# The second rank half of eight factor units: added by an accumulating transfer issued from GpSimd in place of GpSimd additions

## The edit

The load of a unit 8 to 15 brings only its first half (ranks 0 to 3, 512 KB). GpSimd's addition of the second half is replaced, at the same place of its order, by a transfer issued from GpSimd that reads the second half from HBM and adds it to the first in SBUF. VectorE waits for this transfer's own semaphore.

```diff
+        added_in = [sem(f"added_in{i}") for i in range(KT)]
...
             for f in range(NF):
...
-                sp.dma_start(f_slot(f)[0], fac[f]).then_inc(f_arrival(f)[0], 16)
+                if f < KT:
+                    sp.dma_start(f_slot(f)[0], fac[f]).then_inc(f_arrival(f)[0], 16)
+                else:
+                    sp.dma_start(f_slot(f)[0][:, 0:D], fac[f][:, 0:D]).then_inc(f_arrival(f)[0], 16)
...
             def add_ranks(f):
 
                 po.wait_ge(*f_arrival(f))
-                if f > KT:
-
-                    po.wait_ge(f_pooled, f - KT)
-                s = f_slot(f)[0]
-                po.tensor_tensor(s[:, 0:D], s[:, 0:D], s[:, D:2 * D], ALU.add).then_inc(f_pooled, 1)
+                po.dma_start(f_slot(f)[0][:, 0:D], fac[f][:, D:2 * D], accum_op=ALU.add).then_inc(added_in[f - KT], 16)
...
             def add_twos(f):
 
-                dve.wait_ge(f_pooled, f - KT + 1)
+                dve.wait_ge(added_in[f - KT], 16)
```

More of the change, by code:

```diff
@@ L216, in build @@
         ffn_done, res_done, out_done = sem("ffn_done"), sem("res_done"), sem("out_done")
-        f_summed, f_pooled, f_done, f_abs = (
-            sem(n) for n in ("f_summed", "f_pooled", "f_done", "f_abs"))
+        f_summed, f_done, f_abs = (
+            sem(n) for n in ("f_summed", "f_done", "f_abs"))
         ftop_ready, fmax_ready, fmax_read, fs_ready, fhi_done, flo_done = (
```

## The program it belongs to

```python
def q(v):                                  # one scale for the whole tensor
    s = 448.0 / max(amax(abs(v)), 1e-12)
    return clip(v * s, -448, 448).astype(float8_e4m3fn).astype(float32) / s

x = x + q(layernorm(x)) @ q(ctx_2048) + mask          # per batch, 1024 x 1024 x 1024
mixed = einsum('btd,rde->bte', layernorm(x), factors) / sqrt(8) + bias
out = x + mixed
```

## The kernel as it stood

| | before |
|---|---|
| time, median of 3 | 211.22 us |
| the profiled execution's own time | 211.19 us |
| its span on the slowest core | 209.4 us |
| TensorE / weight loads busy | 117.1 / 85.6 us |
| VectorE / ScalarE / GpSimd busy | 166.8 / 154.3 / 94.1 us |
| HBM read | 50.34 MB |

### Its profile

One profiled execution on the slowest core, in us unless ns is written; L12 is line 12 of the kernel. 1 busy time (PEld: TensorE's weight loads), 2 busy tenths in 40 slices (PEclk: granted clock), 3 DMA queues, 4 the chain that ended last, 5 costly groups with the idle time before them and its releaser, 6 DMA issues.

```text
span 209.4 us, 2208 instructions; the slowest of 8 cores (206.5 to 209.4 us)
## 1 busy us (share of the span) xinstructions
PE 117.1 (56%) x714; PEld 85.6 (41%) x714; DVE 166.8 (80%) x213; ACT 154.3 (74%) x230; POOL 94.1 (45%) x57
## 2 busy tenths in 40 slices
PE   4600005433352000000009999999989989999994
PEld 2000004332241000000007685655448978888883
DVE  0365599998999969799989999999999999851111
ACT  2698699899999994499809999999996788500000
POOL 1000039969860000099991000599978999200000
DMA  5999999999999999999999999899960001111111
GB/s 173 262 296 321 319 340 351 326 357 344 332 336 347 346 346 346 338 346 302 310 340 346 330 349 326 269 333 311 319 268 5 27 25 52 53 50 53 50 50 53
DMA packets 9376, 52.59 MB, mean 251 GB/s; under 512 B 1042, under 2 KB 3090, under 8 KB 3348
## 3 DMA queue, kind: packets, MB, share of 16 engines
q1 hardware_dynamic: 9360, 52.43, 74.9%
q10 hardware_dynamic: 4, 0.01, 0.0%
HBM read 50.34 MB, written 2.10 MB: 250 GB/s over the span
## 4 chain that ended last, share of the span: by engine, by line
DVE 32%; DMA 31%; PE 23%; issue 7%; SPq 3%; ACT 1%; DVEq 0%; ACTq 0%
DMA stage<-x_rest 17%; PE ps_f L858 13%; DMA f_hi<-fac 8%; DMA stage<-c_rest 7%; PE ps_f L795 6%; DVE cmx L554 6%; DVE xo L674 4%; DVE sqm L567 4%; DVE ps_att L711 3%; PE ps_att L785 3%; DVE xnT L691 3%; DVE f_lo L699 2%; DVE xnT L586 2%; DVE xo L743 1%; DVE f_lo L735 1%
## 5 line engine op out<-in xcount | busy, mean ns | idle before, releaser
L756 PE MATMUL ps_t<-ident,nbuf 128*128 128x128 f32 x128 | 24.0, 349 | 40.5 <-POOL nbuf L373 24.3
L858 PE MATMUL ps_f<-f_hi,xnT 128*128 128x256 f16 x256 | 43.0, 273 | 0.1
L756 PEld LDWEIGHTS ps_t<-ident,nbuf 128*128 128x128 f32 x128 | 19.8, 182 | 46.1 <-POOL nbuf L373 28.6
L858 PE MATMUL ps_f<-f_lo,xnT 128*128 128x256 f16 x128 | 34.9, 273 | 0.0
L567 DVE TENSOR_REDUCE sqm<-ps_att 128x1 f32<-128x1024 f32 x22 | 26.2, 1215 | 5.8 <-ACT ps_att L445 5.8
L398 POOL TENSOR_TENSOR xnT<-xnT,dscr 128x1024 f32<-128x1024 f32 x7 | 16.5, 2361 | 22.3 <-ACT dscr L458 22.2
L858 PEld LDWEIGHTS ps_f<-f_hi,xnT 128*128 128x128 f16 x256 | 25.0, 98 | 3.4 <-issue 0.5
L777 PE MATMUL ps_t<-ident,sc 128*128 128x128 f32 x4 | 1.5, 384 | 44.3 <-DVE sc L661 24.1
L785 PE MATMUL ps_att<-wq,xqT 128*128 128x512 bf16 x112 | 25.8, 379 | 0.7 <-POOL xqT L403 0.7
L743 DVE SCALAR_TENSOR_TENSOR xo<-ps_f,sc,xo 128x256 f32<-128x256 f32 x16 | 7.7, 480 | 17.5 <-PE ps_f L858 17.5
L434 ACT ACTIVATE f_hi<-stage 128x1024 f32<-128x1024 f32 x18 | 18.7, 1042 | 1.1 <-DMA stage<-x_rest 1.1
(11 more groups left out here) (127 smaller groups left out, 320.4 us busy)
## 6 DMA issues: line engine op xcount, KB each, us to landing
stage<-x_rest SPq DMA_DIRECT2D x9, 1024.0 KB, 22.1
stage<-fac SPq DMA_DIRECT2D x8, 1024.0 KB, 16.9
stage<-c_rest SPq DMA_DIRECT2D x7, 1024.0 KB, 14.3
ctxo<-fac SPq DMA_DIRECT2D x6, 1024.0 KB, 9.8
xo<-x_own SPq DMA_DIRECT2D x4, 1024.0 KB, 11.2
ctxo<-c_own SPq DMA_DIRECT2D x4, 1024.0 KB, 28.1
wq<-c_rest SPq DMA_DIRECT2D x4, 1024.0 KB, 13.6
wq<-x_rest SPq DMA_DIRECT2D x3, 1024.0 KB, 35.4
```

The lines of the kernel that those rows point to most:

```text
L756: last = pe.transpose(dst[:, k * P:(k + 1) * P], src[:, k * P:(k + 1) * P], ident[:, :])
L858: last = pe.matmul(dst, nT[:, t, s, k * P:(k + 1) * P], ff[:, cb, k, :], start=(k == 0 and i == 0), stop=(k == KT - 1 and i == len(parts) ...
```

## A guess before measuring

The prediction took TensorE and VectorE together as the bound, with GpSimd a just-in-time helper. Its terms, -0.3 us returned and +0.5 us for unit 10 landing late, summed to +0.2 us: 211.4 us, between 210.0 and 214.0.

## Timing with the edit

New time over old: 1.0191, so slower.

The kernel with the change takes 215.32 us (median of 4 runs, 215.19 to 216.22) against 211.16 us before (also 4 runs): ratio 1.0191, 95% interval 1.0157 to 1.0224. It is slower by 4.1 us; 211.4 us was forecast. The profiled execution of the changed kernel took 215.19 us, its slowest core's span is 213.3 us.

A forecast was written before the change was run, and what follows sets the result against it.

The forecast's parts named there:

- TensorE and VectorE together bound this stretch: Where GpSimd does the additions: from 172 to 180 us TensorE is busy 7.99 of 8 us, VectorE 7.89.
- GpSimd only had to be in time: GpSimd is a just-in-time helper; only what waited for it is on the path, 0.65 us ahead of the last attention product.
- the forecast's 19 us: Eight additions of about 2.4 us each removed from GpSimd, some 19 us; nothing taken from TensorE or VectorE.
- little could come back: Of TensorE's 0.65 us wait ahead of the last attention product, 0.3 us returns, since that operand also waits for ScalarE.
- The price of the transfer: Each 512 KB accumulating transfer takes 3.5 to 4.5 us with the issue; unit 10 lands 0 to 0.5 us late.
- the sum: Over the whole kernel: -0.3 us returned plus 0.5 us for unit 10 late gives +0.2 us, no change that counts.
- units 12 to 15 land by about 176 us: Issued one behind the other from 165.6 us, landing by about 176; VectorE wants the last two from 176.16.
- The way to the other side: Accumulating transfers at half the loads' rate or less: unit 10 2 us late, unit 15 some 3, 214.5 us; over 1% slower 0.26.

## Review

### Why the prediction was wrong

The transfers in question add the second halves of the factor units 8 to 15, which VectorE takes in that order.

The main cause of the slowdown: the accumulating transfers land later than VectorE takes them in its fixed order. VectorE stands 3.9 us for them on the slowest core (2.06 us for unit 10, 0.99 us for unit 12, 0.88 us for unit 15), TensorE behind it idles 4.3 us more between 158 and 190 us, and the time grows by 4.1 us, from 211.16 to 215.32 us. With the same transfers issued earlier, in pairs, VectorE waits for none of them and the kernel takes as long as before (ratio 1.002, interval 0.998 to 1.006). TensorE's granted clock fell to half for some 3.4 us on two of the eight profiled cores, but in no run on the core that ended last.

- That TensorE and VectorE together bound this stretch, and that GpSimd only had to be in time: right. GpSimd is busy 11.4 us less (94.1 to 82.7 us; the forecast's 19 us left out what the issues occupy), and the kernel with all landings in time gains nothing from it.
- That little could come back: right. TensorE's wait for GpSimd ahead of the last attention product went from 0.65 to about 0.4 us, where 0.3 us was expected to come back.
- The price of the transfer, 3.5 to 4.5 us from issue to landing, from which the sum took a wait of 0.5 us for unit 10 and none for any other: this is the step that failed. It was put together from a 128 KB output store (1.7 us) and the 300 GB/s of plain loads. Measured, unit 10 took 5.4 to 6.4 us over the eight cores. With the adding taken out of the transfer it took 4.0 to 6.1 us, with half the bytes 4.5 to 6.4 us. So the estimate fits a typical plain transfer, but with the adding all cores are above it, and the slowest of eight cores sets the time. Unit 11, which the forecast does not name, was waited for on seven of the eight cores, 0.5 to 1.4 us.
- That units 12 to 15 land by about 176 us: wrong, by the same price. They land one each 2.8 us or so, the last at 181.2 us, 15.9 us after its issue, where the kernel before took the last two from 175.7 us on that core. The transfers' packets took 11.3% of 16 engines over 213.2 us, 24.1 us for 4.19 MB, 174 GB/s; the plain loads took 70.2% for 48.24 MB, 322 GB/s. Taking the adding out gave 8.6% of 211.6 us, 18.2 us for the same bytes, the last landing at 8.5 to 11.6 us, and half of the loss back (213.91 us against 211.92).
- The way to the other side that the forecast named, the accumulating transfer at half the loads' rate, unit 10 late by 2 us and unit 15 by some 3 us, 214.5 us, is in the main what happened, at 174 against 322 GB/s: unit 10 was waited for 2.06 us, unit 15 for 0.88 us, because VectorE had by then been held up by 3.1 us already, and the time is 215.32 us. It was held for the less likely case for lack of any row on such a transfer; the sum took the loads' rate in its place, and the range ended at 214.0 us, below the 214.5 us that this way itself gave.

The Trainium skill, "Collectives: The Full Stack", section "The bandwidth ceiling: the fold count and why AG ≠ RS ≠ AR", says of ReduceScatter, a collective over several cores, that it is slower than the plain gather because the add needs two source reads, and puts it at about half the gather's rate. That these transfers read twice is not shown by any run here. The rates agree in direction: 174 GB/s adding, 322 GB/s for the plain loads; against the same transfers without the adding (4.19 MB in 18.2 us, 230 GB/s) the factor is only 1.3, so that the adding is part of the gap and the rest stays open.

How the loss splits is only partly settled. Taking out the adding, or half of the bytes, leaves +1.0% each, with a wait for unit 10 of about 2 us on the slowest core. Part of that 1.0% may be TensorE's clock: in two of the four runs without the adding, and in one of the four with half the bytes, the core that ended last has a mean clock of 0.992, which is 1.7 us of 212 us. Issuing units 10 and 11 early leaves waits of 1.3 to 3.2 us for the later ones. Both kinds of lateness show as waits, and they overlap; how many of the 4.1 us each is worth stays open, as the time of that last run is known only to a ratio between 1.000 and 1.028.

### What to carry to other kernels

Before an engine's operation is replaced by a transfer, write down for each one when it can be issued and when the consumer takes it, and ask for a margin that the slowest landing of all cores fits in: an accumulating transfer of 512 KB wanted 5.4 to 6.4 us here, and some 2.8 us more for each one queued ahead of it. Taking 11 us of work off an engine that is not the bound brought nothing here, but when the consumer works in a fixed order, it stands for as long as a transfer lands behind its turn. Issued 4 to 11 us earlier, the same transfers were free.

### What the runs showed of the hardware

- Issuing a transfer with the adding occupied GpSimd longer than issuing a plain one. The records are 0.85 to 1.9 us long with the adding, but those of a row overlap: four back to back took 3.5 us, 0.88 us each. Without the adding the records are 0.53 to 0.86 us long, and four took 2.2 us, 0.54 us each; SyncE's issues of the same size took 0.33 to 0.43 us.
- The output stores beside the accumulating transfers were held up. The issues of the changed kernel from 164 to 169 us (count, KB each, us to landing), against a median of 1.7 us before the change:

```profile
y<-xo SPq DMA_DIRECT2D x1, 128.0 KB, 8.8
```

  It cost nothing that shows: with the transfers issued earlier in pairs the store issued between 164 and 169 us still took 5.7 us, and the kernel took as long as before.

- TensorE's granted clock fell after some of its waits, not after all of like length. After 2.22 us without work it was 0.50 from 167.3 to 170.7 us on one core of the changed kernel, and stayed at 1.00 on another. In the 18 runs of the kernel before with which the experiments are compared, no core has a mean below 0.998.

- With the six transfers issued in one go, VectorE's step that forms the low part of half of block 0's factors (both inputs in SBUF) took 5.04 us in place of 1.27 on one core, 1.28 to 1.75 us on the others, while GpSimd issued and then added a bias (two additions in 5.50 us, at 1.28 us each when alone; their records overlap the last issues, which end 2.0 us into them). The Trainium skill, "SBUF — State Buffer", section "Who interferes with whom", says that a VectorE instruction with two SBUF inputs contends with a GpSimd instruction that reads SBUF. The trace agrees in that both engines were slower at the same time; no run here tells whether the issues or the bias additions held it.
